# Two attentions: the shifts of tiles 8 to 31 move from behind VectorE's eighth step into its sixth

**Profile.** How to read it: one execution, slowest core, us unless ns; L and a number is a source line. 1 busy time by engine, 2 the same in 40 slices (tenths; PEclk the granted TensorE clock), 3 DMA queues, 4 the chain that set the end, 5 groups by cost and what they waited for, 6 DMA issues and landing times. The chain is left out here.

```text
span 1194.8 us, 30989 instructions
## 1 busy us (share of the span) xinstructions
PE 1085.3 (91%) x11362; PEld 912.5 (76%) x11362; DVE 791.8 (66%) x1766; ACT 647.5 (54%) x1175; POOL 565.2 (47%) x540
## 2 busy tenths in 40 slices
PE   6989998999999999699999999996899978999970
PEld 4766666779999877488888888885677677999970
DVE  6867997733222433488888888885578956666762
ACT  5516776755566443366666566553578741466630
POOL 4772332226656474563444444432334431776775
PEclk9999999999999999799999999998999978999995
DMA  7014220202223311100000000000101051233342
GB/s 206 10 39 167 60 58 15 88 14 63 81 76 83 118 51 29 35 11 1 0 0 0 0 0 0 0 1 1 20 17 20 10 183 72 76 90 80 86 129 64
DMA packets 59534, 61.30 MB, mean 51 GB/s; under 512 B 12240, under 2 KB 48464, under 8 KB 58928
## 3 DMA queue, kind: packets, MB, share of 16 engines
q1 hardware_dynamic: 49904, 42.17, 11.9%
q0 software_dynamic: 8640, 17.71, 5.8%
q10 hardware_dynamic: 896, 0.17, 0.1%
HBM read 42.32 MB, written 15.60 MB: 48 GB/s over the span
## 5 line engine op out<-in xcount | busy, mean ns | idle before, releaser
L1655 POOL DMA_INDIRECT f_xn<-f_xn_rows,f_source x142 | 136.0, 958 | 140.7 <-DVE f_source L1818 79.0
L1668 POOL DMA_INDIRECT f_rows<-f_slots_y,f_slots x128 | 123.3, 963 | 61.9 <-issue 36.9
L2052 PE MATMUL f_bank<-f_xT,f_w_tile 128*128 128x128 f32 x1136 | 151.4, 277 | 0.0
L2063 PE MATMUL f_bank<-f_w_down,f_hidden 128*128 x1136 | 149.5, 275 | 0.0
L2052 PEld LDWEIGHTS f_bank<-f_xT,f_w_tile 128*128 128x128 f32 x1136 | 139.6, 194 | 0.0
L2063 PEld LDWEIGHTS f_bank<-f_w_down,f_hidden 128*128 128x128 f32 x1136 | 138.0, 192 | 0.0
L1076 POOL TENSOR_TENSOR ret_rstd<-ret_var,ret_minus_half 128x8 f32<-128x8 f32 x32 | 52.7, 1647 | 157.4 <-DVE ret_var L1116 157.1
L906 PEld LDWEIGHTS a_mixed_psum<-a_v_diag,a_probT 128*64 128x64 f32 x2048 | 66.9, 140 | 60.0 <-ACT a_probT L858 44.5
L768 POOL TENSOR_TENSOR X<-X,a_mixed 128x128 f32<-128x128 f32 x64 | 29.2, 456 | 160.7 <-DVE a_mixed L801 157.3
L809 DVE TENSOR_REDUCE a_top<-a_scores 128x16 f32<-128x1024 f32 x64 | 78.4, 1224 | 36.6 <-PE a_scores L891 35.7
L1948 ACT ACTIVATE f_w_tile<-f_w_up 128x512 f32 x142 | 87.6, 620 | 26.6 <-DVE f_owner L1843 24.6
(11 more groups left out here) (290 smaller groups left out, 2688.8 us busy)
## 6 DMA issues: line engine op xcount, KB each, us to landing
f_slots_y<-f_y_out SPq DMA_DIRECT2D x70, 128.0 KB, 2.1
a_v_rows<-in_ctx SPq DMA_DIRECT2D x16, 256.0 KB, 3.9
f_xn_rows<-f_xn SPq DMA_DIRECT2D x16, 256.0 KB, 6.6
f_w_up<-in_f_up SPq DMA_DIRECT2D x1, 2560.0 KB, 9.5
f_w_down<-in_f_down SPq DMA_DIRECT2D x1, 2560.0 KB, 15.3
f_xn<-f_xn_rows,f_source POOLq DMA_INDIRECT x142, 2.5
X<-in_x SPq DMA_DIRECT2D x4, 512.0 KB, 6.4
kv_ctxT<-in_ctxT SPq DMA_DIRECT2D x8, 256.0 KB, 5.8
```

Source lines behind the costliest of these rows:

```text
L1655: pool.indirect_dma_start(out=x_in[:, s % RING, :], out_offset=None, in_=xn_rows[:, :], in_offset=bass.IndirectOffsetOnAxis(ap=source[:, s ...
L1668: pool.indirect_dma_start(out=rows[m % len(rows)][:, t, n, :], out_offset=None, in_=slots_y[0:whole[part] * P, :], in_offset=bass.Indirect ...
L2052: last = pe.matmul(bank_h[m % 3][:, j * P:(j + 1) * P], w_tile[m % W_RING][:, j * P:(j + 1) * P], xT[m % 3][:], start=True, stop=True)
L2063: last = pe.matmul(bank_y[m % 2][:, 0:D].unsqueeze(1), hidden[m % 3][:, j, :], w_down[:, bass.ds(expert + E0, 1), j, :], start=(j == 0), s ...
```

**Starting point.**

- median of 3 runs: 1197.71 us (1195.52 to 1199.13)
- the profiled execution: 1196.57 us, span 1194.8 us
- TensorE, matmuls: 1085.3 us busy, 91% of the span
- VectorE: 791.8 us busy, 66%
- ScalarE: 647.5 us busy, 54%
- GpSimd: 565.2 us busy, 47%
- granted TensorE clock, mean: 0.96 of full speed

**Reference program.**

```python
def _layernorm(x, axis=-1, eps=1e-05):
    m = jnp.mean(x, axis=axis, keepdims=True)
    v = jnp.var(x, axis=axis, keepdims=True)
    return (x - m) / jnp.sqrt(v + eps)
...
x = x + _L0_attn_ref(_layernorm(x, axis=-1), ...)
x = x + _L0_xattn_ref(_layernorm(x, axis=-1), ctx_1024, ctx_1024)   # 16 heads of 8, no projections
x = x + _L0_ffn_ref(_layernorm(x, axis=-1), ...)
x = x + _L1_attn_ref(_layernorm(x, axis=-1), ...)
x = x + _L1_xattn_ref(_layernorm(x, axis=-1), ctx_1024, ctx_1024, ...)   # 16 heads of 8, with wq, wk, wv
x = x + _L1_ffn_ref(_layernorm(x, axis=-1), ...)
```

**Patch.** In both attentions VectorE no longer computes the shifts of tiles 8 to 31 between its written-out steps and its loop, but within its sixth written-out step (`s == 5`), behind the subtraction of tile 3 and ahead of the statistics of tile 0. The operation, the wait ahead of it and ScalarE's wait for it stay as they were.

```diff
         WARM = (32, 8, 8, 8, 6, 6)
+        SHIFTED_AT = UNROLL - 3
...
                         dve.tensor_tensor(prob[b][:], bank_s[b][:],
                                           top[b][:].unsqueeze(2).to_broadcast([P, HEADS, SEQ]), ALU.subtract)\
                             .then_inc(S["shifted"], 1)
+                    if isinstance(i, int) and s == SHIFTED_AT:
+                        shifts(FIRST, TILES)
                     m = s - 5
                     if live(m, N):
                         dve.wait_ge(S["x_updated"], m + 1)
                         dve.bn_stats(g.stats[:, m, :], g.X[:, m, :])
-                skewed(dve, N, 5, step, UNROLL, between=lambda: shifts(FIRST, TILES))
+                skewed(dve, N, 5, step, UNROLL)
```

**After the run.** The edit hardly moved the run time (-0.43%).

| | before | with the change |
|---|---|---|
| median | 1197.71 us (1195.52 to 1199.13, 5 runs) | 1193.25 us (1191.79 to 1193.48, 5 runs) |
| the profiled execution | 1196.57 us, span 1194.8 us | 1191.79 us, span 1190.0 us |
| second attention: first row maximum to that of tile 6 | 26.49 us | 21.34 us |
| second attention: first row maximum to the last statistics | 122.48 us | 116.22 us |

The change took 4.46 us off the median; the ratio of the times is 0.9957, with an interval from 0.9943 to 0.997, which is 3.6 to 6.8 us. The two last rows of the table are differences of starting times in the timeline (before: 843.07, 869.56 and 965.55; after: 844.75, 866.09 and 960.97).

What follows compares the result with a forecast made beforehand. The prediction took ScalarE's wait for the shifts in the second attention, with TensorE's pause and lower clock behind it, as the cost: about 3.3 us waiting plus about 2 us slower matmuls, 1197.7 - 5.3 = 1192.4 us, range 1190.2 to 1195.0.

Steps and rivals of the forecast that it cites:

- The gain lies in the second attention only: First attention: nothing won, as ScalarE copies until 114.46 and the shift was over by then; second attention: 5.3 us.
- It is the wait that costs: Second attention, ScalarE's eighth to ninth step: idle 3.33 us until the shift; the operation itself only moves, counted as 0.
- About 3.3 us of waiting and about 2 us of clock: Second attention, maximum of tile 5 to tile 6: 5.3 us hole, about 3.3 waiting, about 2 slower matmuls.
- 5.3 us less in all, 1192.4 us: Whole kernel: the second attention's 5.3 us reach the end, 1197.7 - 5.3 = 1192.4 us.
- the term for the clock: TensorE behind its pause in the second attention: clock at 0.50, about 2 us of slower matmuls.
- the sum: Whole kernel: 1197.7 - 5.3 = 1192.4 us, with nothing from the first attention and 0 for the moved operation.
- the hole: Second attention: VectorE takes 8.76 us between row maxima where the step before took 3.45; put at 5.3 us.
- The stretch could lose the clock later, and for longer: Strongest way to slower: a second half-speed stretch of 15 us TensorE work gives back 7.5 us, about 1200; slower: 0.03.

**Why the prediction was right.**

**The cause.** The 4.46 us come from one wait in the second attention. ScalarE stood idle 3.33 us between its eighth step, the last one written out, and its ninth, the first of the loop, until VectorE, behind its own eighth step, had worked out the shifts. Behind that wait lay the exponential of tile 4, which needs no shift; behind that the transposes of tile 4 on TensorE, which is busy nearly all the time in this stage (with the change 37.7 of the 40 us from 840 to 880); and during the pause of 3.10 us that this made, TensorE's clock fell to 0.50, so that those transposes took 1.97 us in place of 1.09. With the shift worked out earlier the wait is gone and the clock stays at 1.00.

**The gain lies in the second attention only.** Right. With the second attention changed alone the kernel took 1191.4 us, with the first changed alone 1198.7 us, against 1197.9 us before on the same chip.

**It is the wait that costs.** Right. With the shift left in the sixth step, a useless operation done behind VectorE's eighth step, and ScalarE made to wait for that, the kernel took 1198.5 us, and ScalarE and TensorE waited the same 3.33 and 3.10 us. With VectorE as before and only ScalarE's wait moved, to the layer norm of tile 8 that needs the shift, it took 1194.2 us, and 3.5 of the 5.15 us up to the maximum of tile 6 were gone: the operation's place on VectorE is not the cost. The shift one step later than in the change, ready 0.4 us before ScalarE comes to the wait, gave the same second attention as the change (21.34 us from the first maximum to that of tile 6); another step later, behind the subtraction of tile 5, it gave 26.30 us and 1197.6 us. What decides is whether it comes before or after ScalarE's arrival, not the distance.

**About 3.3 us of waiting and about 2 us of clock.** Right for the step itself. With the wait kept and TensorE's pause filled with useless transposes, the clock held and the step took 6.68 us in place of 8.76, which is 2.08 us for the clock; the 3.17 us that are left to the change's 3.51 us are the wait.

**5.3 us less in all, 1192.4 us.** The median fell by 4.46 us, but the term for the clock was too small: it priced the one step with the pause, and the low level outlasts that step. From the first to the last row maximum of the second attention the trace of before, on which the sum rested, took 112.7 us; the three other kernels that kept the hole (the wait put back, the change in the first attention alone, the shift behind the subtraction of tile 5) took 114.3 to 114.4. In these the low level lasted about 10 us in place of about 7, and the step behind the hole took 5.4 to 5.5 us in place of 3.8. With the hole gone the way is 107.2 to 107.3 us in every trace of a kernel that differs from the change only in the first attention or by one step. So by the traces the hole costs 5.5 to 7.1 us. With one trace of each kernel, it is not shown whether the longer low stretch belongs to the kernel or to the execution.

The medians show 4.5 us of it (the change), 6.0 (the shift one step later) and 6.5 (the second attention alone). What lies between is the rest of the kernel: the second attention of the profiled execution of after began 1.7 us later than that of before, and 29 executions of the kernel before on one chip took from 1195.8 to 1203.5 us. That these medians differ by more than this scatter is not shown, and that the measured time lies within 1 us of 1192.4 is in part luck.

**The stretch could lose the clock later, and for longer.** This did not happen: with the change the clock is at 1.00 in every stretch of 2 us from 840 to 960 us, which is to the end of the second attention. Its last product is faster than in the trace of before (1.11 us in place of 1.90), but it took 1.11 us with the first attention changed alone too, where the hole was kept; so those 0.8 us of the trace of before are not part of what the change won.

**What to carry to other kernels.**

Where a software pipeline is split into written-out steps and a loop, a wait put between the two stands ahead of everything in the loop's first step, not only ahead of the operation that needs it. Look in the timeline at what the waiting engine does next: if that needs nothing of what was waited for, move the producer ahead of the consumer's arrival, or the wait to its use (here the one won 5.15 us and the other 3.5 us up to the maximum of tile 6). When a pause falls on TensorE, read the granted clock behind it too, and beyond the step with the pause, and price that part apart by filling the pause with useless matmuls.

**What the runs showed of the hardware.**

Of two pauses of TensorE in the second attention, the one of 1.54 us, with the wait moved to the layer norm of tile 8, left the clock at 1.00; during the one of 3.10 us, before the change, it fell to 0.50. By the mean clock of stretches of 2 us the lower level then lasted about 7 us before the change (863.4 to 870.2) and about 10 us in the kernel with the wait put back (865.1 to 875.4), for the same pause: its price is not a constant.

Less work on TensorE did not always pay. Without 12 transposes of the identity, which nobody reads, in the second attention TensorE stood still 1.30 to 2.36 us ahead of the transpose of tile 6; with 25 more of them behind that point it stood 1.07 us at the same place; the trace names no releaser ("issue"). The nine other traces show no such pause there. In the trace with the 2.36 us, which lie from 853.2 to 855.6 us, the DMA queues named instruction start no packet between 852.9 and 856.6 us. The Trainium skill, in "Runtime: NRT & Kernel Launch", section "Instruction fetch mechanics", says that engines take in their program block by block and that crossing a block's boundary is mostly hidden. No run here shows that this is the pause; its cause stays open.
